# Second attention of a decoder: projection order, weight requests, merged norms and a small copy of the expert table

### What does this kernel compute?

```python
# first layer, experts (8 experts of 176, shared part of 704)
combine = (jax.nn.one_hot(top_i, E) * top_v[..., None]).sum(axis=1)
for e in range(E):
    gu = x @ gate_up_proj[e].T
    gate, up = gu[:, :I_MOE], gu[:, I_MOE:]
    cur = jax.nn.silu(gate) * up @ down_proj[e].T
    out = out + cur * combine[:, e:e + 1]
# the shared part is scaled by sigmoid(x @ shared_gate_w.T)

# second layer, attention (16 heads of 128, causal)
x = x + _L1_attn_ref(_layernorm(x), wq, bq, wk, bk, wv, bv, wo, bo, ln_g, ln_b)

def _L1_attn_ref(h, ...):
    mu, var = mean(h), mean(square(h - mu))
    xn = (h - mu) * rsqrt(var + EPS) * ln_g + ln_b
    q, k, v = xn @ wq.T + bq, xn @ wk.T + bk, xn @ wv.T + bv
    q, k = rope(q), rope(k)
    o = softmax(causal(q k^T / sqrt(128))) @ v
    return o @ wo.T + bo + h
```

### Which lines change?

- `attention_1`, TensorE: in the first two turns of a head the second projection chunk is issued ahead of the value product (after the output projection) instead of behind it; ScalarE swaps that chunk's halves ahead of the copy of the value product.
- A projection bank is free once VectorE's first rotary instruction has read it (`taken`), not after the second.
- SyncE: the requests for the weights of the next heads (`w`) no longer stand behind the wait for the sums of the head before (`wo`).
- The two layer norms in a row are merged: both inverse roots come from one pair of mean and variance, GpSimd raises them in one instruction, and the normalized residual that was kept in `hn` is folded into x by ScalarE (scale 1 + root, bias); the bias row of the output is added by GpSimd after the first head's projections, where VectorE did both sums between its rotary instructions.
- `experts_0`: a small table (`few`, one copy of each row) is written first, and the routing weights of tiles 0 and 1 are read from it; the large table is written behind them.

```diff
--- before.py
+++ after.py
@@ -1247,6 +1247,7 @@
         pu = [k.ps(ctx, f"m0_pu{i}") for i in range(2)]
         acc = [k.ps(ctx, f"m0_acc{i}") for i in range(4)]
         table = nc.dram_tensor("m0_table", (M0_COLS, M0_PER, T), F32, kind="Internal").ap()
+        few = nc.dram_tensor("m0_few", (M0_COLS, T), F32, kind="Internal").ap()
         sem = lambda name: k.sem("m0_" + name)
         on_vector, on_gpsimd, on_tensor, on_scalar, lows_on_vector, x_split = \
@@ -1254,6 +1255,7 @@
         zero_set = sem("zero_set")
         gu_in, dn_in = [sem(f"gu_in{i}") for i in range(2)], [sem(f"dn_in{i}") for i in range(2)]
         cw_in = [sem(f"cw_in{i}") for i in range(2)]
+        few_out, second_cw = sem("few_out"), sem("second_cw")
         logits, lg_ready, routed, gates, comb_ready = (sem("logits"), sem("lg_ready"), sem("routed"),
                                                        sem("gates"), sem("comb_ready"))
         turnedC, combT_ready, table_out = sem("turnedC"), sem("combT_ready"), sem("table_out")
@@ -1286,8 +1288,13 @@
         def _(sp):
             sp.wait_ge(combT_ready, 2)
             spread_rows = combT[:, :].rearrange("e (o t) -> e o t", o=1).to_broadcast([M0_COLS, M0_PER, T])
+            sp.dma_start(few, combT[:, :]).then_inc(few_out, 16)
+            sp.wait_ge(few_out, 16)
+            of_first = M0_I - P
+            sp.dma_start(cw[0][:, :], few[0:1].to_broadcast([P, T])).then_inc(cw_in[0], 16)
+            sp.dma_start(cw[1][0:of_first, :], few[0:1].to_broadcast([of_first, T])).then_inc(cw_in[1], 16)
+            sp.dma_start(cw[1][of_first:P, :], few[1:2].to_broadcast([P - of_first, T])).then_inc(second_cw, 16)
             sp.dma_start(table, spread_rows).then_inc(table_out, 16)
-            sp.wait_ge(table_out, 16)
             rows = table.rearrange("e g t -> (e g) t")
             def weights_of(n, par):
@@ -1308,8 +1315,7 @@
                 g = rows[bass.ds(n * (P // M0_GRAN), P // M0_GRAN)]
                 return g.rearrange("(g o) t -> g o t", o=1).to_broadcast([P // M0_GRAN, M0_GRAN, T])
-            weights_of(0, 0)
-            weights_of(1, 1)
+            sp.wait_ge(table_out, 16)
             with sp.Fori(0, PAIRS) as i:
                 for s in range(2):
                     step(i * 2 + s, s)
@@ -1429,6 +1435,8 @@
             def times_combine(n, par):
                 dve.wait_ge(cw_in[par], arrivals(n, par, 0))
+                if early(n, 2) and n == 1:
+                    dve.wait_ge(second_cw, 16)
                 for h in range(2):
                     dve.wait_ge(up_done, 2 * n + h + 1)
                     if not early(n, 1):
@@ -1542,7 +1550,10 @@
         v = sb("v", [P, 2, NT, P])
         t1 = [sb(f"t1{i}", [P, 2, S]) for i in range(2)]
         t2 = [sb(f"t2{i}", [P, 2, S]) for i in range(2)]
-        hn = sb("hn", [P, NT, D])
+        spread2 = sb("spread2", [P, 2, NT])
+        root2 = sb("root2", [P, 2, NT])
+        grown = sb("grown", [P, NT])
+        shift = sb("shift", [P, NT])
         nS = [sb(f"nS{i}", [P, 3 * P]) for i in range(2)]
         nm = [sb(f"nm{i}", [P, 2]) for i in range(2)]
         Pm = [sb(f"Pm{i}", [P, 3 * P]) for i in range(2)]
@@ -1563,9 +1574,11 @@
         w_high, w_split, wo_high, wo_split, wv_high, wv_split = (sem("w_high"), sem("w_split"), sem("wo_high"),
                                                                  sem("wo_split"), sem("wv_high"), sem("wv_split"))
         swapped, OT_high, x_high = sem("swapped"), sem("OT_high"), sem("x_high")
-        ln, rstd_ready, h_ready, xn_ready = sem("ln"), sem("rstd_ready"), sem("h_ready"), sem("xn_ready")
+        ln, rstd_ready, centred, xn_ready = sem("ln"), sem("rstd_ready"), sem("centred"), sem("xn_ready")
         turned, xT_ready, based = sem("turned"), sem("xT_ready"), sem("based")
+        shifts, grown_x = sem("shifts"), sem("grown_x")
         proj, roped, chunk, v_ready = sem("proj"), sem("roped"), sem("chunk"), sem("v_ready")
+        taken = sem("taken")
         scored, maxed, probs, turnedP, PT_ready = (sem("scored"), sem("maxed"), sem("probs"),
                                                    sem("turnedP"), sem("PT_ready"))
         weighed, rec_ready = sem("weighed"), sem("rec_ready")
@@ -1634,23 +1647,48 @@
         @block.sync
         def _(sp):
             sp.dma_start(wo[1][:, :], src["a1_wo"][1]).then_inc(wo_in[1], 16)
-            with sp.Fori(0, (A1_H - 2) // 2) as i:
-                sp.wait_ge(wv_split, i * 2 + 2)
-                sp.dma_start(wv[:, :], src["a1_wv"][bass.ds(i + 1, 1)].rearrange("g p n -> p (g n)")).then_inc(wv_in, 16)
-                for s in range(2):
-                    h = i * 2 + (2 + s)
-                    sp.wait_ge(chunk, (h - 1) * 4)
-                    sp.dma_start(w[s][:, :], src["a1_w"][bass.ds(h, 1)].rearrange("g p n -> p (g n)"))\
-                        .then_inc(w_in[s], 16)
-                    sp.wait_ge(added, (h - 1) * A1_U)
-                    sp.dma_start(wo[s][:, :], src["a1_wo"][bass.ds(h, 1)].rearrange("g p n -> p (g n)"))\
-                        .then_inc(wo_in[s], 16)
+
+            def of_head(tile, name, h):
+                part = src[name][h] if isinstance(h, int) else src[name][bass.ds(h, 1)].rearrange("g p n -> p (g n)")
+                return sp.dma_start(tile[:, :], part)
+
+            def w_of(h, s):
+
+                sp.wait_ge(chunk, (h - 1) * 4)
+                of_head(w[s], "a1_w", h).then_inc(w_in[s], 16)
+
+            def wo_of(h, s):
+                sp.wait_ge(added, (h - 1) * A1_U)
+                of_head(wo[s], "a1_wo", h).then_inc(wo_in[s], 16)
+
+            def wv_of(pair):
+                sp.wait_ge(wv_split, pair * 2)
+                of_head(wv, "a1_wv", pair).then_inc(wv_in, 16)
+
+            w_of(2, 0)
+            with sp.Fori(0, (A1_H - 4) // 2) as i:
+                wv_of(i + 1)
+                w_of(i * 2 + 3, 1)
+                wo_of(i * 2 + 2, 0)
+                w_of(i * 2 + 4, 0)
+                wo_of(i * 2 + 3, 1)
+            wv_of(A1_H // 2 - 1)
+            w_of(A1_H - 1, 1)
+            wo_of(A1_H - 2, 0)
+            wo_of(A1_H - 1, 1)
         @block.gpsimd
         def _(pool):
             set_exponent(nc, k, rstd_ready)
-            for turn in range(2):
-                inverse_root(nc, pool, k, ln, rstd_ready, turn)
+            exponents = k.minus_half[:, :].rearrange("p (a n) -> p a n", a=2)
+            for half in range(2):
+                cols = slice(half * HALF, (half + 1) * HALF)
+                pool.wait_ge(ln, (half + 1) * 2 * HALF)
+                nc.gpsimd.tensor_scalar(spread2[:, 0, cols], k.mv[:, cols, 1], LN_EPS, None, ALU.add)
+                nc.gpsimd.tensor_scalar(spread2[:, 1, cols], k.mv[:, cols, 1], 1.0 + LN_EPS, LN_EPS * LN_EPS,
+                                        ALU.mult, ALU.add).then_inc(rstd_ready, 1)
+                pool.wait_ge(rstd_ready, root_ready(0, half) - 1)
+                nc.gpsimd.tensor_tensor(root2[:, :, cols], spread2[:, :, cols], exponents, ALU.pow).then_inc(rstd_ready, 1)
             def low(counter, n, whole, part, done, by=1):
                 pool.wait_ge(counter, n)
@@ -1687,6 +1725,9 @@
             w_low(1, 1)
             wo_low(0, 0)
             project(0, 0)
+            for t in range(NT):
+                pool.wait_ge(grown_x, t + 1)
+                nc.gpsimd.tensor_tensor(k.x[:, t, :], k.x[:, t, :], rows[:, 2, :], ALU.add).then_inc(based, 1)
             heads(pool, step)
         @block.scalar
@@ -1710,9 +1751,18 @@
             high_of(nc, wvs[0][:, :], wv[:, :]).then_inc(wv_high, 2)
             w_to_high(1, 1)
             wo_to_high(0, 0)
-            for j in (0, 2, 1, 3):
-                act.wait_ge(turned, (j % NH2) + 1)
-                high_of(nc, part_of(k.xs[0], j), turn_banks[j][:, :]).then_inc(x_high, 1)
+            def grow(half):
+
+                act.wait_ge(shifts, half + 1)
+                for t in range(half * HALF, (half + 1) * HALF):
+                    nc.scalar.activation(k.x[:, t, :], k.x[:, t, :], ACT.Identity, bias=shift[:, t:t + 1],
+                                         scale=grown[:, t:t + 1]).then_inc(grown_x, 1)
+
+            for half in range(2):
+                grow(half)
+                act.wait_ge(turned, half + 1)
+                for j in (half, 2 + half):
+                    high_of(nc, part_of(k.xs[0], j), turn_banks[j][:, :]).then_inc(x_high, 1)
             def swap(X, par, c):
@@ -1755,12 +1805,12 @@
                             wo_to_high(H + 1, 1 - par)
                     if len(cc) > 0 and cc[0] < 4:
                         swap(H + 1, 1 - par, cc[0])
+                    if len(cc) > 1:
+                        swap(H + 1, 1 - par, cc[1])
                     if exists(H, b, 1, first, drain):
                         h, u, _ = after(H, b, 1)
                         act.wait_ge(weighed, h * A1_U + (u + 1))
                         high_of(nc, OT[u % 2][0][:, :], pO[u % 2][:, 0:2 * P]).then_inc(OT_high, 1)
```

(39 more changed lines are left out.)

### Where does the old version spend its time?

The page is one execution under the profiler, slowest core; times in us unless marked ns, Lnnn a source line. Parts: engine busy times, 40 slices in busy tenths (PEclk is TensorE's granted clock), DMA queues, the critical chain, the costliest instruction groups (busy, mean ns, idle before and its releaser), DMA issues. The chain is left out here.

```text
span 1175.5 us, 21063 instructions
## 1 busy us (share of the span) xinstructions
PE 1026.4 (87%) x6998; PEld 823.4 (70%) x7000; DVE 765.5 (65%) x2208; ACT 623.1 (53%) x1549; POOL 398.8 (34%) x376
## 2 busy tenths in 40 slices
PE   5799999999988976699993699999999998779987
PEld 4567777777755545488883488888888886457866
DVE  6667767777643665255556876767677763647983
ACT  2178777777744741234341376776767664124322
POOL 6476666666542001000002243434343421010250
PEclk9999999999988995799997799999999999779998
DMA  4251121210014000454540000101010100001111
GB/s 147 66 181 33 33 56 47 54 46 2 2 40 166 2 1 1 92 122 101 117 93 5 19 7 31 30 19 36 22 36 13 37 5 2 0 1 29 53 41 37
DMA packets 27248, 53.57 MB, mean 46 GB/s; under 512 B 4565, under 2 KB 11797, under 8 KB 26788
## 3 DMA queue, kind: packets, MB, share of 16 engines
q1 hardware_dynamic: 27172, 52.60, 16.7%
HBM read 42.56 MB, written 1.63 MB: 38 GB/s over the span
## 5 line engine op out<-in xcount | busy, mean ns | idle before, releaser
L382 POOL TENSOR_TENSOR sb_a_P<-sb_a_P,sb_a_rec 128x512 f32<-128x512 f32 x128 | 130.3, 1042 | 107.3 <-DVE sb_a_rec L587 107.3
L464 ACT ACTIVATE sb_a_P<-sb_a_nS,sb_a_nm 128x257 f32<-128x257 f32 x256 | 128.2, 508 | 19.3 <-DVE sb_a_nm L576 19.0
L576 DVE CUSTOM_DVE_ANT_0 sb_a_nS<-a_pS,sb_a_mask,sb_a_nsink 128x256 f32<-128x256 f32 x256 | 107.7, 478 | 40.5 <-PE a_pS L700 40.5
L473 ACT COPY sb_xn<-a_pT 128x512 f32<-128x512 f32 x128 | 75.0, 586 | 83.6 <-PE a_pT L714 82.9
L1726 ACT ACTIVATE sb_a_t<-a_pp,sb_a_w 64x512 f32<-64x512 f32 x128 | 87.5, 684 | 24.4 <-PE a_pp L142 22.1
L142 PE MATMUL a_pp<-sb_x_high,sb_a_w_low 128*128 128x512 f32 x188 | 83.3, 443 | 10.6 <-DVE sb_a_t L1799 4.5
L142 PE MATMUL a_pY<-sb_a_wo_high,sb_a_OT_low 128*128 128x256 f32 x256 | 76.1, 297 | 15.0 <-DVE sb_a_OT_low L135 12.7
L714 PE MATMUL a_pT<-sb_ident,sb_a_P 128*128 128x128 f32 x512 | 82.0, 283 | 4.1 <-ACT sb_xn L473 4.1
L1797 DVE SCALAR_TENSOR_TENSOR sb_a_t<-a_pp,sb_a_w,sb_a_cs 128x512 f32<-128x512 f32 x64 | 47.7, 745 | 54.3 <-ACT sb_a_t L1726 54.3
L714 PEld LDWEIGHTS a_pT<-sb_ident,sb_a_P 128*128 128x128 f32 x512 | 55.3, 141 | 39.5 <-issue 32.2
L1669 POOL TENSOR_TENSOR sb_a_qT<-sb_a_t 128x512 f32<-128x512 f32 x32 | 41.5, 1297 | 118.3 <-DVE sb_a_t L1799 118.3
(11 more groups left out here) (365 smaller groups left out, 3069.6 us busy)
## 6 DMA issues: line engine op xcount, KB each, us to landing
sb_m_cw<-m_table SPq DMA_DIRECT2D x17, 512.0 KB
sb_a_kr<-sb_a_kall SPq DMA_DIRECT2D x56, 128.0 KB, 2.4
sb_f_w<-f_w SPq DMA_DIRECT2D x12, 384.0 KB, 3.2
sb_m_gu<-m_gu SPq DMA_DIRECT2D x17, 256.0 KB, 6.7
sb_a_w<-a_w SPq DMA_DIRECT2D x16, 257.0 KB, 2.7
sb_m_dn<-m_dn SPq DMA_DIRECT2D x17, 128.0 KB, 6.8
sb_a_w<-a_w SPq DMA_DIRECT2D x8, 259.0 KB, 2.8
sb_a_wo<-a_wo SPq DMA_DIRECT2D x8, 256.0 KB, 2.6
```

Source lines behind the costliest of these rows:

```text
L382: nc.gpsimd.tensor_tensor(part, part, rec[b % 2][:, h, :].rearrange("p (q o) -> p q o", o=1) .to_broadcast([P, 2, S]), ALU.mult).then_inc( ...
L464: out = nc.scalar.activation(Pm[b % 2][:, h, qt, 0:S + 1], nS[:, h, qt, 0:S + 1], ACT.Exp, bias=nm[b % 2][:, h, qt:qt + 1], scale=-1.0, ac ...
L473: nc.scalar.copy(PT[h], pT[:, :]).then_inc(PT_ready, 1)
L576: out = nc.vector.tensor_tensor_reduce(nS[:, h, qt, 0:S], pS[h][:, qt * S:(qt + 1) * S], wmask[:, qt, :], -1.0, nsink[par][:, h:h + 1], AL ...
```

### What were the times without the change?

| what | value |
|---|---|
| device time, median of three | 1176.79 us |
| profiled execution, own time | 1177.25 us |
| profiled execution, span | 1175.5 us |
| mean granted TensorE clock | 0.945 |

### Faster or slower?

The edit saved 1.6% of the run time.

The kernel after takes 1156.05 us (median of four runs, 1154.27 to 1157.53) against 1175.5 us in the same comparison: a ratio of 0.984 (95% interval 0.980 to 0.988), about 19 us faster. The profiled execution has a span of 1152.8 us, at a mean granted clock of 0.953.

The account below looks back on a forecast made before the run. TensorE was taken to bound the second attention's steady part (242.56 of 253 us busy), VectorE the part ahead of the heads. Terms 14 + 5.5 + 2.5 + 3 = 25 us off 1177 gave 1152 us, range 1140 to 1167.

Parts of the forecast that it names:

- The greatest term: Second attention's heads: next head's weights requested earlier give TensorE back 1.0 us a head, 14 us over 14 heads.
- The prediction's 19.5 us a head: Steady part of the second attention: one head every 19.5 us, from 253 us over 13 heads.
- The new order of chunk and value product: Heads: output projection gets less lead, yet still about 2 us after the wide turns; put at nothing.
- The feared cost: Heads: ScalarE's swap delays the output projection 0.7 us in two turns of 16 heads, 22 us; 1188 us; slower: 0.04.
- The earlier freeing of a bank: Second attention's heads: projection banks freed earlier, put at nothing.
- Merged norms: Ahead of the heads: two passes of four tiles and their statistics drop from VectorE, 5.5 us, all on the path.
- VectorE bounds this stretch: Ahead of the second attention's heads VectorE is the bound, busy 18.69 of 19 us.
- The adds moved to GpSimd: Before the heads: VectorE's dropped sums save some 6 us, GpSimd's eight adds take most back; 2.5 us stay.
- The small table: Experts: first routing weights come about 7 us sooner for VectorE, which waited 12.83 us; put at 3 us.
- the third tile queues behind the large table: Experts: the third tile's weights now queue behind the large table, one reason the gain there was held to 3 us.

### Why was the prediction right in sum, and where its terms were off?

The kernel became 19 us faster (1175.5 to 1156.05 us), against 25 us forecast and a range of 1140 to 1167 us. In the two traces 22.7 us lie between the spans, and almost half of that, 10.8 us, comes from earlier weight requests.

**Main cause: the weight requests.** The greatest term, 14 us, was said to come from asking for the next head's weights earlier: ScalarE waited for them 13 times, 33.1 us in all. That is the cause. The kernel before with these requests alone took 1167.87 us against 1177.04; the kernel after with the old requests took 1169.81 against 1156.05 for the unaltered one. From the second head's first scores to the last head's, 14 heads take 257.4 us with the requests alone and 257.3 us with the whole change, against 268.1 us before. ScalarE's timeline shows what happened in one fourth turn before, and in the answering place after (start us, length, idle before and releaser):

```profile
761.66 0.19 ACT L1744 ACTIVATION_READ_ACCUMULATOR sb_a_Pm<-sb_a_nS,sb_a_nm 128x1 f32 x1
765.21 0.62 ACT L130 CAST sb_a_w_high<-sb_a_w 128x512 fp32r<-128x512 f32 x1 [3.37 <-DMA sb_a_w<-a_w]
765.74 0.37 ACT L130 CAST sb_a_OT_high<-a_pO 128x256 fp32r<-128x256 f32 x1
```

```profile
746.50 0.18 ACT L1794 ACTIVATION_READ_ACCUMULATOR sb_a_Pm<-sb_a_nS,sb_a_nm 128x1 f32 x1
746.59 0.60 ACT L130 CAST sb_a_w_high<-sb_a_w 128x512 fp32r<-128x512 f32 x1
747.73 0.37 ACT L130 CAST sb_a_OT_high<-a_pO 128x256 fp32r<-128x256 f32 x1 [0.53 <-PE a_pO L1991]
```

The requests themselves, on SyncE's queue, in two heads before and then in one after (`w` are the weights in question, `wo` and `wv` its neighbours):

```profile
742.03 0.33 SPq L1646 DMA_DIRECT2D sb_a_wo<-a_wo  x1
742.64 0.33 SPq L1643 DMA_DIRECT2D sb_a_w<-a_w  x1
760.47 0.33 SPq L1646 DMA_DIRECT2D sb_a_wo<-a_wo  x1
761.58 0.33 SPq L1639 DMA_DIRECT2D sb_a_wv<-a_wv  x1
762.20 0.33 SPq L1643 DMA_DIRECT2D sb_a_w<-a_w  x1
```

```profile
727.32 0.33 SPq L1653 DMA_DIRECT2D sb_a_wo<-a_wo  x1
730.84 0.33 SPq L1653 DMA_DIRECT2D sb_a_w<-a_w  x1
```

Before, the weights were asked for at 762.20 us, behind a wait for sums they do not depend on, and ScalarE's in-order stream stood until 765.21, with the copy of the value product (765.74) behind it, whose low part TensorE then needed: 1.36 us of idle at 766.61. After, they are asked for at 730.84 and used at 746.59, some 16 us later.

**The size of that term.** It was put at 1.0 us a head, 14 us in all; it is 10.8 us over 14 heads in the traces, 0.77 us a head. The estimate was taken from one head of 19.57 us with a fourth turn of 5.39 us. Heads alternate: six of the 14 had fourth turns of 5.1 to 5.4 us, seven in between 4.0 to 4.2 us, and both kinds fell to 3.77; the last of the 14, which asks for no more weights, took 3.78 us before as well. So a head gains 1.3 to 1.6 us, the next 0.2 to 0.5. The queue rows above show why: in every second head the request for `wv` stands between, so that `w` is asked for 1.7 to 2.0 us after `wo` instead of 0.6 us; ScalarE then waited 3.0 to 3.4 us, in the other heads 1.9 to 2.1 us. Of ScalarE's 33.1 us less than a third had reached TensorE. The prediction's 19.5 us a head came from counting 13 heads in 253 us; the 14 heads took 268.1 us, 19.15 us each. Its sum does not use that number.

**The new order of chunk and value product** was put at nothing, and is nothing: with it undone the kernel took 1156.69 us, and the 14 heads 257.5 us. The feared cost, an output projection that waits 0.7 us longer in each wide turn (the first two of a head), did not show either: wide turns take about 5.15 us with either order.

**The earlier freeing of a bank** was put at nothing too, and is worth nothing in the heads: the kernel with the early requests alone lacks it and has the same heads. It does remove a wait. Before, TensorE stood idle in the third turn of every second head until VectorE's second rotary instruction was done, since only then did the bank count as free; after, it stands idle in the same turn for the low part of the value product, which comes later in VectorE's stream. Before and then after:

```profile
741.15 0.38 PE L142 MATMUL a_pp<-sb_a_wv_high,sb_x_low 128*128 128x256 f32 x1 [0.50 <-DVE sb_a_t L1799]
```

```profile
728.09 0.39 PE L142 MATMUL a_pY<-sb_a_wo_high,sb_a_OT_low 128*128 128x256 f32 x1 [0.61 <-DVE sb_a_OT_low L135]
```

That turn takes some 4.7 us in all these kernels, against 3.9 us in the other heads. What a faster VectorE would give there was not tried.

**Merged norms** were put at 5.5 us; 19.5 became 13.6 us, 5.9 off. With the two norms one after the other again, and VectorE's sums between the rotary instructions, that stretch took 19.5 us and the kernel 1162.6 us. That VectorE bounds this stretch was right: it is busy for 13.53 of 14 us. Part of what remains reads as contention with GpSimd, though no run took GpSimd's work away: four tiles scaled by the root take 4.70 us beside GpSimd's low parts (4.69 us before), and 1.66 us once those are done. Before and then after:

```profile
644.33 4.69 DVE L182 SCALAR_TENSOR_TENSOR sb_xn<-sb_xn,sb_rstd,sb_a_rows 128x256 f32<-128x256 f32 x4
```

```profile
634.12 4.70 DVE L1837 SCALAR_TENSOR_TENSOR sb_xn<-sb_xn,sb_a_root,sb_a_rows 128x256 f32<-128x256 f32 x4
...
639.42 1.66 DVE L1837 SCALAR_TENSOR_TENSOR sb_xn<-sb_xn,sb_a_root,sb_a_rows 128x256 f32<-128x256 f32 x4
```

The Trainium skill, "SBUF — State Buffer", section "SBUF: two separate sides", says that VectorE and GpSimd share one pair of ports, and that a VectorE operation with two inputs in SBUF and a GpSimd operation that reads SBUF lock each other out for a whole instruction instead of slowing down evenly. The trace agrees: the longest single one of these eight took 1494 ns against a median of 476 ns, 1.0 us more, while GpSimd's subtractions took 1.36 to 1.44 us each.

**The adds moved to GpSimd.** Without VectorE's sums between the rotary instructions the first head was to start some 6 us sooner, and GpSimd's eight adds, which VectorE waits for ahead of the heads, were to give most of it back, leaving 2.5 us. The direction was right and the rest smaller, 1.2 us. From the first low part of x to the first head's first scores it takes 14.2 us instead of 20.1, 5.9 us less. But the first head then takes 22.4 us instead of 17.7, 4.6 us more, since VectorE waits 5.59 us for eight adds of 5.55 us in all. With that wait moved to VectorE's first sum into x, the stretch from the first low part of x to the second head's first scores takes 31.4 us instead of 36.6, and the kernel took 1150.59 us.

**The small table** was put at 3 us. The experts took 180.1 us with it, 184.8 us before and 184.3 us in the kernel after without it, so it is worth 4.2 to 4.6 us (5.5 us between medians with and without it). The first weighted product starts at 479.25 instead of 490.60 us, 10 us sooner against the start of the stage, more than the 7 us estimated. But the third tile's gate and up weights are asked for only once the large table is written, at 485.66 us, and ScalarE waits for them; the step of the prediction that the third tile queues behind the large table holds. It did so before as well (485.15 us), behind a wait for a table that this request does not read. Waits of 470 to 500 us, before and then after:

```profile
DVE sb_m_hT L1436 <- DMA sb_m_cw<-m_table: 12.8, 1, 12.8
...
ACT sb_m_gu_high L130 <- DMA sb_m_gu<-m_gu: 3.1, 1, 3.1
```

```profile
ACT sb_m_gu_high L130 <- DMA sb_m_gu<-m_gu: 9.1, 2, 7.2
...
PE m_pg L142 <- DVE sb_m_hu L1434: 6.2, 2, 4.0
```

Together: heads 10.8, norms 5.9, experts 4.6, first head 1.2 are 22.5 us, with 1.1 us less and 0.9 us more in parts that the change does not touch. The forecast was 3.2 us too high in the heads and 1.3 us in the first head, and 1.6 and 0.4 us too low in experts and norms, 2.5 us too high in all. The other 3 us between the 25 forecast and the 19 measured are the distance of these two executions from their medians.

### What carries over to other kernels?

In a queue that issues transfers in order, look for a request that stands behind a wait it does not need: here a weight load stood behind the sums that only its neighbour's buffer required, and the engine that used it stopped with unrelated work behind it. Moving that request gave about half of the whole gain, while the reordering of matmuls gave nothing. The experts still have such a request, for the third tile's weights behind the large table, and ScalarE waits 7.2 us for it; moving it was not tried. When work is moved off an engine, put the wait for it at its first use, not ahead of the loop: that difference alone was 5.2 us here. Estimate from both of two alternating iterations, not from the worse one.

### What did the runs show of the hardware?

The cost of a stall can be more than the stall. With the old requests in the kernel after, one fourth turn took 7.12 us instead of 3.77. ScalarE waited 4.01 us there and TensorE 2.00 us, and in the stretch around it the granted clock is 0.88, between stretches at 1.00 (TensorE's timeline, then the stretches):

```profile
720.03 0.41 PE L142 MATMUL a_pY<-sb_a_wo_high,sb_a_OT_low 128*128 128x256 f32 x1 [2.00 <-DVE sb_a_OT_low L135]
```

```profile
700.00:714.00 14.00, 14.00 (x88) 12.16 (x86) 9.78 (x32) 10.86 (x27) 4.81 (x5) 1.00 0.01 2
714.00:728.00 14.00, 11.99 (x68) 10.67 (x67) 6.73 (x21) 6.44 (x21) 3.28 (x3) 0.88 0.16 49
728.00:742.00 14.00, 13.16 (x89) 11.62 (x88) 11.59 (x36) 10.36 (x27) 7.66 (x6) 1.00 0.11 28
```

TensorE had been busy without a break (14.00 of 14 us) and ran at the level of 2.4 GHz; the pair of score matmuls (128x256) took 0.60 us at the start of that turn and 0.93 us at the start of the next, so after its idle time TensorE ran at the level of 1.2 GHz. It happened once in the heads of this trace; in the kernel before, idle times of up to 1.38 us in the same place left the clock at 1.00. The turn of 7.12 us took 1.7 us more than its counterpart in the kernel before (5.42 us), and the next one 0.6 us more (5.69 against 5.13 us): 2.3 of the 3.5 us between the 271.6 us that the 14 heads took in that kernel and the 268.1 us before, with the same requests. The rest was not isolated.
